# Linear layers, attention and the store of a transformer block: four stages run one after another, against one stage of 256 steps

**Trace summary.** One profiled execution on the slowest core, in us unless ns is written; L12 is line 12 of the kernel. 1 busy time (PEld: TensorE's weight loads), 2 busy tenths in 40 slices (PEclk: granted clock), 3 DMA queues, 4 the chain that ended last, 5 costly groups with the idle time before them and its releaser, 6 DMA issues. The chain is left out here.

```text
span 2821.3 us, 33738 instructions
## 1 busy us (share of the span) xinstructions
PE 2104.8 (75%) x8554; PEld 842.8 (30%) x8636; DVE 1977.3 (70%) x3207; ACT 1235.1 (44%) x1735; POOL 974.4 (35%) x808
## 2 busy tenths in 40 slices
PE   2462688888888888887425546789999999999876
PEld 2461122222222222221125534422222222222254
DVE  5124698989998989999951233588888888888321
ACT  0111555555555555555101100126666666666700
POOL 1442566666666666666224412000000000000000
PEclk9986777777777777776657855679999999999955
DMA  4122433322222222222021200511111111111001
GB/s 135 54 59 29 90 65 68 76 62 60 60 60 61 60 60 60 60 61 60 0 73 55 57 12 4 178 37 33 35 33 30 29 35 35 31 33 29 12 0 30
DMA packets 130313, 142.71 MB, mean 51 GB/s; under 512 B 30402, under 2 KB 74489, under 8 KB 130233
## 3 DMA queue, kind: packets, MB, share of 16 engines
q1 hardware_dynamic: 114616, 128.15, 19.0%
q0 software_dynamic: 4096, 8.40, 1.0%
q10 hardware_dynamic: 11520, 5.25, 0.6%
HBM read 80.53 MB, written 27.66 MB: 38 GB/s over the span
## 5 line engine op out<-in xcount | busy, mean ns | idle before, releaser
L1721 DVE TENSOR_REDUCE heads_top<-heads_ps_m 128x1 f32<-128x512 f32 x1024 | 639.5, 683 | 125.1 <-PE heads_ps_m L1613 107.0
L722 POOL TENSOR_TENSOR mamba_dBu<-mamba_u_rep,mamba_Bs 128x1024 f32<-128x1024 f32 x256 | 598.9, 2353 | 302.9 <-DVE mamba_hs L1081 224.3
L1587 ACT ACTIVATE heads_pT<-heads_ps_s 128x1024 f32<-128x1024 f32 x512 | 495.6, 1019 | 163.1 <-PE heads_ps_s L1627 148.3
L829 ACT ACTIVATE mamba_psA<-mamba_dt_rep,mamba_aneg 128x512 f32<-128x512 f32 x512 | 349.6, 688 | 464.1 <-DVE mamba_hs L1081 462.8
L1613 PE MATMUL heads_ps_m<-attn_k,attn_q 128*128 128x512 bf16 x989 | 380.7, 391 | 41.6 <-DMA attn_k<-k_rows 19.9
L956 PE MATMUL mamba_psY<-mamba_hC,mamba_sel_y 128*64 128x512 f32 x1024 | 362.8, 798 | 64.9 <-DVE mamba_hC L1090 64.9
L1627 PE MATMUL heads_ps_s<-attn_q,attn_k 128*128 128x512 bf16 x978 | 358.9, 383 | 21.7 <-ACT heads_pT L1587 17.8
L1081 DVE TENSOR_TENSOR_SCAN mamba_hs<-mamba_psA,mamba_state,mamba_dBu 128x512 f32<-128x512 f32 x256 | 314.2, 1269 | 30.4 <-POOL mamba_dBu L722 19.4
L1081 DVE TENSOR_TENSOR_SCAN mamba_hs<-mamba_psA,mamba_dBu 128x512 f32<-128x512 f32 x256 | 298.7, 1208 | 51.1 <-POOL mamba_dBu L722 32.2
L1090 DVE TENSOR_TENSOR mamba_hC<-mamba_hs,mamba_psC 128x1024 f32<-128x1024 f32 x256 | 306.4, 1197 | 5.5 <-DVE mamba_hs L1081 5.3
L950 PE MATMUL mamba_psC<-mamba_dblS,mamba_sel_c 16*128 16x512 f32 x256 | 186.2, 814 | 127.7 <-DVE mamba_hC L1090 127.7
(11 more groups left out here) (306 smaller groups left out, 2453.2 us busy)
## 6 DMA issues: line engine op xcount, KB each, us to landing
mamba_Bs<-b_rows SPq DMA_DIRECT2D x32, 1024.0 KB, 10.2
mamba_dt_rep<-mamba_part SPq DMA_DIRECT2D x64, 256.0 KB, 4.5
mamba_u_rep<-mamba_part SPq DMA_DIRECT2D x64, 256.0 KB, 4.8
attn_k<-k_rows SPq DMA_DIRECT2D x128, 96.0 KB, 2.3
moe_w<-in_L_ffn_W_dram SPq DMA_DIRECT2D x16, 512.0 KB
attn_q<-q_rows SPq DMA_DIRECT2D x64, 102.0 KB
q_rows<-qkv_part SPq DMA_DIRECT2D x24, 256.0 KB, 2.9
k_rows<-qkv_part SPq DMA_DIRECT2D x24, 256.0 KB, 3.3
```

Source lines behind the costliest of these rows:

```text
L722: pool.tensor_tensor(dBu[:, g % B_RING], u_rep[:, k, 2 * h:2 * h + 2, :], Bs[:, k, p:p + 1, :].broadcast_to([P, 2, W]), ALU.mult).then_inc ...
L829: act.activation(psA[:, n % A_RING], dt_rep[:, u % 2, q], ACT.Exp, scale=aneg[:, layer(u), p, q:q + 1]).then_inc(s["dA"], 1)
L1587: act.activation(pT[:, t % 2, j, :], ps_s[:, j, :], ACT.Exp, scale=SCALE).then_inc(s["prob"], 1)
L1721: v.tensor_reduce(top[:, k, j, q, c:c + 1], ps_m[:, n % MAX_BANKS, :], AX.X, ALU.max).then_inc(s["top"], 1)
```

**Starting point.**

- time, median of 3 runs: 2822.95 us (2819.7 to 2823.53)
- profiled execution, its own time: 2823.01 us
- its span: 2821.3 us
- busy share of the span: TensorE / VectorE / ScalarE / GpSimd: 75% / 70% / 44% / 35%
- mean TensorE clock granted: 0.801 of full speed

**Computes.**

```python
def _layernorm(x, axis=-1, eps=1e-05):
    m = jnp.mean(x, axis=axis, keepdims=True)
    v = jnp.var(x, axis=axis, keepdims=True)
    return (x - m) / jnp.sqrt(v + eps)

def _L1_attn_ref(x, w_qkv, b_qkv, w_proj, b_proj):
    NUM_HEADS = 16
    B, N, C = x.shape
    H = NUM_HEADS
    D = C // H
    scale = D ** (-0.5)
    qkv = x @ w_qkv + b_qkv
    qkv = qkv.reshape(B, N, 3, H, D)
    q, k, v = (jnp.moveaxis(qkv, 2, 0)[i] for i in range(3))
    scores = jnp.einsum('bqhd,bkhd->bhqk', q.astype(jnp.float32), k.astype(jnp.float32)) * scale
    attn = jax.nn.softmax(scores, axis=-1).astype(q.dtype)
    out = jnp.einsum('bhqk,bkhd->bqhd', attn, v).reshape(B, N, C)
    return out @ w_proj + b_proj

def _L1_ffn_ref(hidden_states, W, b, lora_down, lora_up, down_aux, up_aux):
    ALPHA = 1.0
    lilora_weight = up_aux @ (lora_up @ (lora_down @ down_aux))
    base = jnp.einsum('bsi,oi->bso', hidden_states, W) + b
    delta = jnp.einsum('bsi,oi->bso', hidden_states, lilora_weight)
    return base + ALPHA * delta

...
    x = x + 0.5 * _L1_ffn_ref(_layernorm(x, axis=-1), L1_ffn_W, L1_ffn_b, L1_ffn_lora_down, L1_ffn_lora_up, L1_ffn_down_aux, L1_ffn_up_aux)
    x = x + _L1_attn_ref(_layernorm(x, axis=-1), L1_attn_w_qkv, L1_attn_b_qkv, L1_attn_w_proj, L1_attn_b_proj)
    x = x + 0.5 * _L1_ffn_ref(_layernorm(x, axis=-1), L1_ffn_W, L1_ffn_b, L1_ffn_lora_down, L1_ffn_lora_up, L1_ffn_down_aux, L1_ffn_up_aux)
    return x
```

**Patch.** The functions for the weight, the linear layer, the attention and the store (all shown above) go, and one stage takes their place. It walks through 256 steps, a step being one tile of 128 keys for one pair of heads. In a step TensorE forms four score products, four products for the maxima of 14 steps later, and the value products of the step before. The queries and keys of the two heads lie on rows 0 to 63 and 64 to 127, a product reads only the rows of its head, and a score product of one head alternates with a maximum product of the other. One copy of queries and keys serves both kinds of product. The maxima go to three rows of the queries in SBUF by transfers, and no longer through DRAM. The output of a pair keeps channels as rows: transfers move it and its sums to their places, and it is divided after all heads of a sequence. The linear layer, the normalisation and the queries, keys and values of the next sequence, and the division, projection, second linear layer and store of the previous one, are placed as single units between the products of the steps, through the same ring of three PSUM banks that the maxima use. GpSimd takes over normalising, the bias additions and the splitting into bf16 parts. Only the first sequence's layers stand ahead of the steps and only the last one's behind them.

```diff
--- before.py
+++ after.py
...
+def tail_stage(nc, x_tok, ident, W, b, lora_down, lora_up, down_aux, up_aux, w_qkv, b_qkv, w_proj, b_proj, q_dram,
+               k_dram, out_dram):
...
+    STEPS = PAIRS * BT
+    ALL = BATCHES * STEPS
...
+    LEAD = 14
+    RING = 3
+    KEEP = 4
     RANK, DD = lora_down.shape
     UD = lora_up.shape[0]
...
+    BEFORE = {("turn0", 0): 9, ("turn0", 1): 10, ("lin0", 0): 12, ("lin0", 1): 13, ("turnq", 0): 21, ("turnq", 1): 22,
+              ("q", 0): 24, ("q", 1): 25, ("k", 0): 26, ("k", 1): 28, ("v", 0): 29, ("v", 1): 30}
+    AFTER = {("spread", 0): 7, ("spread", 1): 8, ("proj", 0): 16, ("proj", 1): 17, ("turn1", 0): 32, ("turn1", 1): 33,
+             ("lin1", 0): 37, ("lin1", 1): 38}
+    NORM0, NORMQ, NORM1 = (3, 4, 5), (14, 15, 16), (18, 19, 21)
+    RECIP, SPLIT_Q, SPLIT_K = 5, 29, 31
...
+    def extra(t):
+        if t % BT == TURN_MAX and 0 <= (t + 5) // BT < ALL_PAIRS:
+            return ("max_turn", 0, (t + 5) // BT)
+        if t < 0:
+            return None
+        seq, i = divmod(t, STEPS)
+        for (kind, half), step in BEFORE.items():
+            if i == step and seq + 1 < BATCHES:
+                return (kind, half, seq + 1)
+        for (kind, half), step in AFTER.items():
+            if i == step and seq >= 1 and seq <= BATCHES:
+                return (kind, half, seq - 1)
+        return None
+    PLAN = []
+    for kind, half in BEFORE:
+        PLAN.append((kind, half, 0))
+    for t in range(-LEAD, ALL):
+        for k in range(4):
+            if t + LEAD < ALL:
+                PLAN.append(("max", k, t + LEAD))
+            if k == 1 and extra(t):
+                PLAN.append(extra(t))
+    for kind, half in AFTER:
+        PLAN.append((kind, half, BATCHES - 1))
...
+        qs = mem.sb("qs", [P, KEEP, L], BF16)
+        ks = mem.sb("ks", [P, KEEP, L], BF16)
...
+        ps_s = mem.ps("ps_s", [P, 2, L])
+        ps_m = mem.ps("ps_m", [P, RING, 512])
+        ps_o = mem.ps("ps_o", [P, 512])
...
+            def load_pair(g):
+                seq, pair = divmod(g, PAIRS)
+                k = g % KEEP
+                if g >= KEEP:
+                    sp.wait_ge(s["s_mm"], 2 * BT * (g - KEEP + 1))
+                if pair == 0:
+                    sp.wait_ge(q_stored, STORES * (seq + 1))
+                    sp.wait_ge(k_stored, STORES * (seq + 1))
                 for j in range(2):
+                    sp.dma_start(qs[64 * j:64 * j + QR, k, :], q_dram[seq, 2 * pair + j]).then_inc(qk_landed[k], 16)
+                    sp.dma_start(ks[64 * j:64 * j + QR, k, :], k_dram[seq, 2 * pair + j]).then_inc(qk_landed[k], 16)
+            def place_peaks(g):
+                k = g % KEEP
+                sp.wait_ge(s["peak_split"], g + 1)
+                for j in range(2):
+                    for n in range(MAX_PARTS):
+                        row = 64 * j + QR + n
+                        sp.dma_start(qs[row:row + 1, k, :].rearrange("o (t c) -> o t c", c=P),
+                                     peak_part[BT * j:BT * j + BT, n, :]).then_inc(peak_landed[k], 16)
+            def move_out(g):
+                seq, pair = divmod(g, PAIRS)
+                sp.wait_ge(s["oT"], g + 1)
+                if pair == 0 and seq >= 2:
+                    sp.wait_ge(s["scaled"], 2 * (seq - 1))
+                for j in range(2):
+                    for c in range(2):
+                        row, channel = 32 * (2 * j + c), D * (2 * pair + j)
+                        cols = slice(512 * c, 512 * c + 512)
+                        sp.dma_start(oTa[channel:channel + D, seq % 2, cols],
+                                     oT[row:row + D, g % 2, :]).then_inc(moved[g % 2], 16)
+                        sp.dma_start(sums[2 * pair + j:2 * pair + j + 1, seq % 2, cols],
+                                     oT[row + D:row + VW, g % 2, :]).then_inc(moved[g % 2], 16)
...
+            for g in range(3):
+                load_pair(g)
+            place_peaks(0)
+            for g in range(ALL_PAIRS):
+                seq, pair = divmod(g, PAIRS)
+                if g + 3 < ALL_PAIRS:
+                    load_pair(g + 3)
+                if g:
+                    move_out(g - 1)
+                if g + 1 < ALL_PAIRS:
+                    place_peaks(g + 1)
+                if pair == 4 and seq + 1 < BATCHES:
+                    store_parts(seq + 1)
+                if pair == 5 and seq:
+                    store_out(seq - 1)
+            move_out(ALL_PAIRS - 1)
...
+            def norm(kind, seq):
+                n = NORM[kind, seq]
+                k = n % 2
+                pool.wait_ge(s["guess"], 2 * n + 2)
+                if n >= 2:
+                    before = NORMS[n - 2]
+                    pool.wait_ge(s["m_mm"], PLACE[TURN_OF[before[0]], 1, before[1]] + 1)
+                v, y, t, mean = fix[:, 0], guess[:, k, 1], fix[:, 1], mv[:, k, :, 0]
+                own.count(pool.tensor_scalar(v, mv[:, k, :, 1], EPS, 1.0, ALU.add, ALU.mult))
+                own.step(pool.tensor_tensor(t, y, y, ALU.mult))
+                own.step(pool.tensor_tensor(t, t, v, ALU.mult))
+                own.step(pool.tensor_scalar(t, t, -0.5, 1.5, ALU.mult, ALU.add))
+                own.step(pool.tensor_tensor(rstd[:], y, t, ALU.mult))
+                own.step(pool.tensor_tensor(t, rstd[:], mean, ALU.mult))
+                own.step(pool.tensor_scalar(shift[:], t, -1.0, 1.0, ALU.mult, ALU.mult))
+                for q in range(BT):
+                    last = pool.tensor_scalar(xn[:, k, q], x_tok[:, BT * seq + q], rstd[:, q:q + 1], shift[:, q:q + 1],
+                                              ALU.mult, ALU.add)
+                last.then_inc(s["normed"], 1)
+                pool.wait_ge(s["normed"], n + 1)
+                tok = x_tok[:, BT * seq:BT * seq + BT, :]
+                if kind == "q":
+                    pool.wait_ge(s["w_ready"], 1)
+                bias = out_bias if kind == "q" else lin_bias
+                pool.tensor_tensor(tok, tok, bias[:].broadcast_to([P, BT, C]), ALU.add).then_inc(s["biased"], 1)
...
+            def split(seq, w):
+                done, stores = ((s["split_q"], q_stored), (s["split_k"], k_stored))[w]
+                pool.wait_ge(s["read_a"], READ[PLACE["qk"[w], 1, seq] + 1][1])
+                if seq:
+                    pool.wait_ge(stores, STORES * seq)
+                own.step(pool.tensor_copy(part[:, w, 0, :], full[:, w, :]))
+                own.step(pool.tensor_tensor(full[:, w, :], full[:, w, :], part[:, w, 0, :], ALU.subtract))
+                own.step(pool.tensor_copy(part[:, w, 1, :], full[:, w, :]))
+                pool.tensor_tensor(part[:, w, 2, :], full[:, w, :], part[:, w, 1, :], ALU.subtract).then_inc(done, 1)
...
+            def guess_rstd(kind, seq):
+                n = NORM[kind, seq]
+                k = n % 2
+                act.wait_ge(s["aggr"], n + 1)
+                act.activation(guess[:, k, 0], mv[:, k, :, 1], ACT.Ln, bias=eps[:, 0:1]).then_inc(s["guess"], 1)
+                act.wait_ge(s["guess"], 2 * n + 1)
+                act.activation(guess[:, k, 1], guess[:, k, 0], ACT.Exp, scale=-0.5).then_inc(s["guess"], 1)
...
+            def weights(t, j):
+                n = 2 * t + j
+                act.wait_ge(s["s_mm"], n + 1)
+                if t >= 2:
+                    act.wait_ge(s["pv"], t - 1)
+                act.activation(pT[:, t % 2, j, :], ps_s[:, j, :], ACT.Exp, scale=SCALE).then_inc(s["prob"], 1)
+            def copy_out(g):
+                act.wait_ge(s["pv"], BT * (g + 1))
+                if g >= 2:
+                    act.wait_ge(moved[g % 2], 16 * 8 * (g // 2))
+                act.activation(oT[:, g % 2, :], ps_o[:], ACT.Copy).then_inc(s["oT"], 1)
...
+            def maximum(m, k):
+                g, q = divmod(m, BT)
+                j, c = 1 - k // 2, k % 2
+                rows = slice(64 * j, 64 * j + QR)
+                if q == 0 and k == 0:
+                    pe.wait_ge(qk_landed[g % KEEP], 64 * (g // KEEP + 1))
+                out = free(("max", k, m))
+                pe.matmul(out, qs[rows, g % KEEP, P * q:P * q + P], ks[rows, g % KEEP, 512 * c:512 * c + 512],
+                          start=True, stop=True).then_inc(s["m_mm"], 1)
+            def score(t, j, c):
+                g, i = divmod(t, BT)
+                rows = slice(64 * j, 64 * j + KR)
+                if c == 0:
+                    if i == 0 and j == 0:
+                        pe.wait_ge(peak_landed[g % KEEP], 16 * 2 * MAX_PARTS * (g // KEEP + 1))
+                    if t:
+                        pe.wait_ge(s["prob"], 2 * (t - 1) + j + 1)
+                last = pe.matmul(ps_s[:, j, 512 * c:512 * c + 512], ks[rows, g % KEEP, P * i:P * i + P],
+                                 qs[rows, g % KEEP, 512 * c:512 * c + 512], start=True, stop=True)
+                if c == 1:
+                    last.then_inc(s["s_mm"], 1)
+            def values(t):
+                g, i = divmod(t, BT)
```

(204 more changed lines are left out.)

644 lines of the change are left out of this document (219 added, 425 removed).

**Forecast.** With products side by side, VectorE's maxima were to bound the steps at 2.4 us; terms of 65, 34, 581, 85, 29, 60 and 37 us sum to 891 in place of 1184, giving 2530 us, range 2450 to 2620.

**Effect.**

| | before | after |
|---|---|---|
| time, median | 2821.32 us (2818.76 to 2823.53) | 2549.1 us (2547.63 to 2550.77) |
| span of the profiled execution | 2821.3 us | 2548.7 us |
| ahead of the first exponent, from 1637 us | 243 us | 93 us |
| first exponent to the last pair's output | 792 us | 777 us |
| behind it | 149 us | 41 us |

What follows compares the result with a forecast made beforehand.

Steps and rivals of the forecast that it cites:

- The layers' own stages: Layers outside the steps: 65 us ahead of the first maximum, 37 for the last sequence's projection, linear layer and store.
- the 34 us forecast: Ahead of the steps with exponents: 14 steps of maxima alone take 34 us.
- TensorE relieved, VectorE the limit: In a step: with two heads' products side by side, TensorE needs about 0.9 + 1.06 us, VectorE's maxima 2.4.
- The steps, said to take 755 us in all: 242 steps of 2.4 us, 581; VectorE's moved work, 85; last 14 steps at ScalarE's pace, 29; waits, 60.
- 581 us for the maxima: In 242 steps: 32 maxima take 19.22 us, 0.60 each, so 2.4 us a step.
- 85 for VectorE's other work: Between the maxima: statistics, additions, scaling, reciprocals and copies of maxima that move there take 85 us.
- 60 for waits: In the steps: waits between engines that take turns on three banks cost 60 us.
- VectorE as the limit of all these steps: In the 242 steps with maxima: VectorE sets the pace at 2.4 us each, inserted layers included.
- If the products don't run side by side, near 2590 us: In the steps: TensorE needs 2.8 us plus some 0.3 for inserted layers, about 60 us more, still faster.
- The way to a slower kernel: In steps paced by VectorE: idling TensorE's clock halves, about 4.5 us a step, about 2930 us; chance of slower 0.05.

**Why the prediction was right.**

The forecast was 2530 us, between 2450 and 2620; the kernel took 2549. The main cause is the one stage of 256 steps in place of the four stages, and most of its gain needs no products side by side: with that stage, but products over all 128 rows one after another, the kernel took 2596 us, 227 us less than before. The rest of the 272 us, about 47, comes with the products that run two at a time: 2596 against 2549 us.

No run divides the 227 us further, and none tells what placing the maxima in SBUF or the work moved to GpSimd gave. From the traces two main parts can be estimated:

- About 140 us are the layers. Outside the steps 349 us became 101, and about 107 of those came back in the steps: with full rows they took 822 us, where 242 steps of 2.83 us and the last 14 in 30 us make 715.
- About 75 us are the seam at the end of each pair of heads, where the output was turned and the maxima were copied. Before, a step took 3.14 us on average, but 2.83 inside a pair. In the new stage with full rows a step without layers takes 2.83 us on average too. The prediction has no term for this.

The rest is the stretch from the first maximum to the first exponent, 42 us before and 34 now. Products in pairs take a step without layers from 2.83 to 2.54 us, about 70 us over the 242 steps that hold maxima, but steps with layers gain less, so that 47 are left.

- **The layers' own stages, said to shrink to about 100 us (65 ahead of the first maximum, 37 behind the steps): right.** Before they took 200 and 149 us, at a granted clock of 0.56 and 0.52 and with TensorE, the busiest engine, at work for 125 of 201 and 102 of 148 us. Now they take 59, for the first sequence alone, and 41. The 14 steps of maxima alone took the 34 us forecast.
- **TensorE relieved, VectorE the limit: right where no layers lie.** A pair of products starts together every 0.23 us, and VectorE is busy 24.66 of 25 us there, 2.5 us a step. With each maximum taken over half the columns the kernel took 84 us less, so VectorE's work was on the path. On products of few rows the Trainium skill (TensorE: Matmul & The Clock Gate, "Why this matters for your kernels") says that one of 32 rows takes as long as one of 128 and that the gain is in running several at once. The trace agrees: products of 48 and 51 rows that follow each other on the same rows start 0.22 to 0.23 us apart, as those of 128 rows do.
- **The steps, said to take 755 us in all: 777.** For the 242 steps with maxima the terms were 581 us for the maxima, 85 for VectorE's other work and 60 for waits. They measured 605, 64 and 78, so waits and maxima were sized too small and the other work too large. One reciprocal of 16 x 1024 takes 6.53 us; with the reciprocals cut into pieces the kernel took 22 us less.
- **VectorE as the limit of all these steps: only in part.** In the second and third sequence the 39 steps that hold layers took 145 and 137 us in the change, and 124 and 130 with maxima over half the columns. That saves 22 and 8 us, and VectorE's busy time fell by 39 in each. TensorE is busy 93% of the time from 2000 to 2050 us, where layers lie, and takes its work in a fixed order; which of its waits there counts was not isolated.
- **"If the products don't run side by side, near 2590 us": near with 128 rows, with some luck.** That kernel took 2596 us. But 3.1 us times 256 is 794, which is 39 us and not 60 above the 755 of the same steps, so the prediction's own terms give about 2570; the steps then took 822. For half-filled products, of 48 and 51 rows, the figure is wrong: with the order changed so that neighbours use the same 64 rows the kernel took 2764 us.
- **The way to a slower kernel, a clock that falls because VectorE sets the pace: not here, but a fall was near in another place.** Where VectorE sets the pace of a step the clock stayed at 1.00, with TensorE busy 23.3 of 25 us (in the 14 steps of maxima alone, ahead of them, it was 0.50, which cost nothing: they took the 34 us forecast). It fell behind each long reciprocal and in steps with layers. Over all steps it was 0.95 in the change, 0.99 with full rows, and half for 150 to 200 us at a time when half-row products ran one by one. So the crossed order, each product next to one of the other head, does more than save time on TensorE: it makes the half-row products affordable. The same crossing in the old stages gained only 24 us: inside a pair a step fell from 2.83 to 2.49 us, but the seam at each pair's end stayed and the clock over the pairs fell from 1.00 to 0.92.

**What to carry to other kernels.**

When stages run one after another at a low clock and no engine is busy throughout, look for the longest stage with idle engines, place the others' work in it, and let it run on without a seam between its parts: the two together gave 227 of 272 us here, while the faster products alone gave 24 us in the old order and 47 in the new one. Products on part of the rows should be arranged so that two run together; one by one they cost more here (2764 us) than products padded with zeros (2596). In a stage of short turns on a small ring of buffers, cut a long instruction (here 6.5 us) into pieces of a turn's length, even if its sum of work grows a little (here to 7.4 us).

**What the runs showed of the hardware.**

- A busy TensorE in the records did not bring its clock back. With half-row products one by one it was busy 50 of 50 us at half clock and stayed there for about 150 us; a step with layers then took 6.7 us (30 maxima in 50 us), about twice the change's. With full rows, or half rows in pairs, the clock was back at 1.00 within 25 us of the start of each reciprocal. The Trainium skill (TensorE: Matmul & The Clock Gate, "What's actually happening") says that activity releases the throttle; where busy time in the profile is taken for activity, these rows do not agree. What else counts was not tested.
- VectorE's reciprocal is slow per column: 6.53 us for 1024 columns and 0.92 us for 128, both on 16 partitions, so 6.3 ns for each further column. A maximum takes 0.683 us for 512 columns and 0.417 for 256, so 1.0 ns for each further one.
- A pause of 5.7 us on TensorE, behind a reciprocal, was followed by half its clock: value products of 1.05 us took 1.90.
